# A two-layer cross-attention decoder on eight cores: the first attention by chunks over two shared banks, context products moved and partly unsplit, all orders written out

## The chip, the cores and the metric

One Trainium2 chip, all eight NeuronCores. The batch of 32 is divided, four sequences a core; the cores run the same program and don't talk to each other. The time is device microseconds of the slowest core. Engines: TensorE (PE), VectorE (DVE), ScalarE (ACT), GpSimd (POOL), and the DMA queues, most of them fed by SyncE (SP).

## The reference

`x` and `ctx` are (32, 64, 512). Four residual steps, all in fp32:

```python
# layer 0, linear attention, 8 heads of 64; channels are the 64 positions of the sequence
qh, kh, vh = (einsum('bcn,oc->bon', t, W) for (t, W) in ((ln(x), Wq), (ctx, Wk), (ctx, Wv)))
qh = softmax(qh, axis=-2) * SCALE;  kh = softmax(kh, axis=-1)
context = einsum('bhdn,bhen->bhde', kh, vh)
out = einsum('bhde,bhdn->bhen', context, qh)
out = einsum('bcn,oc->bon', out, Wo) + bo
x = x + out / norm(out, axis=1) * g * sqrt(64)
# layer 0, FFN: 8 rank-16 experts, softmax router, on ln(x)
x = x + 2 * einsum('bshr,hor,bsh->bso', low, B, 8 * softmax(ln(x) @ Wr.T + br))
# layer 1, grouped attention: 32 query heads, 8 key/value heads of 128
kv = concat([ctx, ln(x)], axis=1)
q = rms(ln(x) @ Wq);  k = rms(kv @ Wk);  v = kv @ Wv
x = x + softmax(q @ k.T / sqrt(128)) @ v @ Wo
# layer 1, FFN with int weights scaled by blocks of 32
x = x + x @ ((w_q - 128) * scales).T
```

## The kernel before, in words

A core holds its four sequences as two pairs `p` of 128 rows. Every engine runs a list of named steps, `PE_ORDER`, `ACT_ORDER`, `POOL_ORDER`, `DVE_ORDER`; `in_order` calls them one after another, and they wait for each other by semaphores alone. A step name carries its indices: `project_k:1.2` is pair 1, chunk 2. After the lists, a loop over `i` from 4 to 13 issues the steady attention steps in one fixed order, and the lists `PE_END` and its like close. `i` counts (group, pair): 8 key/value groups times 2 pairs.

*First attention.* For pair `p` and chunk `j` of 128 channels, `project_k` and `project_q` (lines 363 and 352) make two fp32 products with 64 contraction rows each, one per sequence `b`. VectorE takes maxima and subtracts, ScalarE takes the exponential, VectorE sums, GpSimd normalises q. `transpose_k` (381) and `transpose_q` (372) then transpose column block `j` over all four chunks `c`, so the first of them waits for the last exponential of its pair. All `transpose_k` write the bank `tkp` and all `transpose_q` the bank `tqp`; ScalarE's `copy_k` and `copy_q` (675, 669) empty it before the next. `context` (393) multiplies by the transposed context, 512 columns a product, into `gmp`. `value_output` (402) makes Wv times Wo per head; `mix` (412) puts it onto the copied context; `scale_mix` divides by the key sums; `output` (422) applies it to the queries. Then norm (`sum_squares`, `inverse_norm`, `widen`, `widen_norm`), residual, FFN (`transpose_y`, `router_and_low`, `transpose_low`, `ffn_output`), second norm, `transpose_z`, and the split of z into the latents `latent_t`.

*Split products.* In the second layer each fp32 operand is held as a high part, copied to fp32r by ScalarE, and a low part, the difference. `three_products` (1351 to 1353) makes high x high, high x low and low x high. The keys and values of the context don't depend on the first layer: `context_project:g` makes them for group `g` (24 products of 256 columns) from weights that ScalarE (770) and VectorE (1174) split in two stages, in memory shared with `w_o[1]`; four raw buffers, refilled as `ckv_low` permits. `context_evacuate`, `context_values`, `context_root`, `context_scale` and `context_keys` finish them.

*Second attention*, per `i`: `keys_values`, `queries`, their RMS scaling (square on ScalarE 835, sum on VectorE 1223, root on GpSimd 979 and 980, scale on VectorE 1230), transposes, `scores`, softmax, `transpose_probs`, `attend`, `output_project`. Weights for the next group are split in quarters: `kq_high` (ScalarE, 805) and `kq_low` (GpSimd, 973), `wo_high` (817) and `wo_low` (1198). SP loads them in one queue, each load waiting for the low part of the group whose buffer it takes. At the end come the last FFN's column sums, `transpose_u` and `last_ffn`.

## Time and profile before

| | |
|---|---|
| median of 3 runs | 287.91 us (287.05 to 287.99) |
| profiled execution | 287.59 us |
| its span on the slowest core (core 5) | 285.5 us |
| spans of the eight cores | 281.9 to 285.5 us |
| busy: PE, ACT, DVE, POOL | 260.1, 195.2, 194.6, 160.4 us |
| DMA | 31.0 MB, mean 109 GB/s |

### The profile page before, as it was taken

To read this page: it belongs to the slowest core of one execution; us is meant where nothing else is said; L and a number is where in the kernel's file an instruction comes from. 1 tells how busy PE (TensorE), PEld (TensorE's weight loads), DVE (VectorE), ACT (ScalarE), POOL (GpSimd) and SP (SyncE) were. 2 spreads that over 40 slices of the span, in tenths; PEclk is the share of its full clock that TensorE was granted. 3 is DMA by queue.
4 is the path that set the end of the run, shared out by engine and by line. 5 is a ranking of instruction groups with operands and counts; after the bars stand their busy time and mean duration, and the time that the engine had idled before them with its cause. 6 is when DMAs were issued, how large, how long until landed. Compare 5 with 4: busy or idle time off the path is not lost.

```text
span 285.5 us, 4775 instructions; the slowest of 8 cores (281.9 to 285.5 us)
## 1 busy us (share of the span) xinstructions
PE 260.1 (91%) x1558; PEld 203.3 (71%) x1558; DVE 194.6 (68%) x358; ACT 195.2 (68%) x506; POOL 160.4 (56%) x182
## 2 busy tenths in 40 slices
PE   0697888889999799999999999999999999999895
PEld 0233335347666687998898888988898889887774
DVE  0479766886645877578778675857675767787563
ACT  2257576775777674899977878787878787777320
POOL 1100640167407754898897868776877686412830
PEclk9999899999999999999999999999999999999999
DMA  5980002008020273126451454235514520832001
GB/s 123 273 285 20 0 3 73 1 0 291 5 76 0 75 245 126 34 90 216 143 158 34 178 184 171 75 125 187 180 21 168 187 73 2 243 128 73 0 3 73
DMA packets 9529, 31.01 MB, mean 109 GB/s; under 512 B 1568, under 2 KB 1824, under 8 KB 9504
## 3 DMA queue, kind: packets, MB, share of 16 engines
q1 hardware_dynamic: 9216, 30.17, 32.0%
q10 hardware_dynamic: 288, 0.52, 0.8%
q8 instruction: 13, 0.21, 0.3%
q14 instruction: 12, 0.10, 0.1%
HBM read 30.17 MB, written 0.52 MB: 108 GB/s over the span
## 4 chain that ended last, share of the span: by engine, by line
PE 52%; ACT 4%; DVE 2%; issue 2%; POOL 2%; ACTq 0%; DVEq 0%
PE tqp L1351 5%; PE tqp L1353 5%; PE tqp L1352 5%; PE op L1351 5%; PE op L1352 5%; PE op L1353 5%; PE kp L564 5%; PE qp L576 2%; PE kp L548 2%; PE gmp L1353 2%; PE gmp L1352 2%; PE gmp L1351 2%; PE qp L1351 2%; PE qp L1353 2%; PE qp L1352 2%
## 5 line engine op out<-in xcount | busy, mean ns | idle before, releaser
L973 POOL TENSOR_TENSOR l_wkq<-raw_kq,l_wkq 128x768 fp32r<-128x768 f32 x32 | 58.8, 1845 | 11.9 <-ACT l_wkq L805 11.9
L933 POOL TENSOR_TENSOR qn<-qn,qrec 128x1024 f32<-128x1024 f32 x8 | 15.3, 1910 | 26.4 <-DVE qrec L1089 26.4
L859 ACT ACTIVATE p_exp<-kp,bias 128x128 f32<-128x128 f32 x64 | 22.8, 370 | 9.0 <-DVE bias L1240 9.0
L805 ACT ACTIVATE l_wkq<-raw_kq 128x768 fp32r<-128x768 f32 x32 | 26.9, 844 | 0.2
L1351 PE MATMUL tqp<-l_wo,oT 128*128 128x512 f32 x64 | 26.5, 415 | 0.5 <-issue 0.5
L1351 PE MATMUL op<-l_wkq,latent_t 128*128 128x512 f32 x64 | 26.5, 414 | 0.1
L1352 PE MATMUL op<-l_wkq,latent_t 128*128 128x512 f32 x64 | 25.3, 395 | 0.0
L1353 PE MATMUL tqp<-l_wo,oT 128*128 128x512 f32 x64 | 25.2, 394 | 0.0
L1353 PE MATMUL op<-l_wkq,latent_t 128*128 128x512 f32 x64 | 25.2, 394 | 0.0
L1352 PE MATMUL tqp<-l_wo,oT 128*128 128x512 f32 x64 | 24.9, 389 | 0.0
L1223 DVE TENSOR_REDUCE q_ss<-q_sq 128x4 f32<-128x512 f32 x16 | 10.9, 683 | 19.1 <-ACT q_sq L835 19.1
L998 POOL TENSOR_TENSOR p_norm<-p_exp,prec 128x512 f32<-128x512 f32 x16 | 19.8, 1238 | 7.4 <-DVE prec L1246 7.4
L363 PE MATMUL kp<-cn,l_wk 64*128 64x512 f32 x32 | 13.8, 856 | 9.4 <-DMA l_wk<-in_l_wk 6.8
L702 ACT ACTIVATE kexp<-kp,knmax 128x512 f32<-128x512 f32 x16 | 10.9, 685 | 12.3 <-DVE knmax L1069 12.1
L1351 PE MATMUL gmp<-l_wkq,latent_t 128*128 128x256 f32 x64 | 18.7, 293 | 0.0
L1069 DVE TENSOR_REDUCE knmax<-kp 128x2 f32<-128x1024 f32 x8 | 9.7, 1216 | 12.6 <-PE kp L363 12.6
L1353 PE MATMUL gmp<-l_wkq,latent_t 128*128 128x256 f32 x64 | 18.2, 285 | 0.0
L1352 PE MATMUL gmp<-l_wkq,latent_t 128*128 128x256 f32 x64 | 18.1, 283 | 0.0
L564 PEld LDWEIGHTS kp<-kT_all,l_qT 128*128 128x128 f32 x128 | 16.3, 191 | 1.6 <-issue 0.7
L564 PE MATMUL kp<-kT_all,l_qT 128*128 128x128 f32 x128 | 17.0, 276 | 0.3 <-issue 0.3
L980 POOL TENSOR_TENSOR q_r<-q_ms,consts 128x4 f32<-128x4 f32 x16 | 16.5, 1034 | 1.3
L979 POOL TENSOR_TENSOR q_ms<-q_ss,consts 128x4 f32<-128x4 f32 x16 | 7.3, 459 | 17.0 <-DVE q_ss L1223 17.0
(223 smaller groups left out, 815.4 us busy)
## 6 DMA issues: line engine op xcount, KB each, us to landing
raw_kq<-in_l_w SPq DMA_DIRECT2D x16, 768.0 KB, 4.9
raw_kv<-in_l_w SPq DMA_DIRECT2D x8, 512.0 KB, 8.3
obuf<-in_l_w SPq DMA_DIRECT2D x8, 512.0 KB, 4.9
raw_wo<-in_l_w SPq DMA_DIRECT2D x8, 512.0 KB, 3.8
raw_kq<-in_f_wq SPq DMA_DIRECT2D x3, 256.0 KB, 4.9
raw_kq<-in_f_sc SPq DMA_DIRECT2D x3, 256.0 KB, 5.6
cn<-in_ctx SPq DMA_DIRECT2D x2, 256.0 KB, 6.3
xres<-in_x SPq DMA_DIRECT2D x2, 256.0 KB, 7.2
```

The source lines that it names most:

```text
L363: nc.tensor.matmul(kp[b], wk_raw[rows(b), j * P:(j + 1) * P], cn[p][rows(b), :], start=True, stop=True).then_inc(S["k_proj"], 1)
L564: mm = nc.tensor.matmul(sp_[:, at:at + P], qT[:, b, half * P:(half + 1) * P], keys(i, b), start=True, stop=True)
L702: nc.scalar.activation(kexp[b][:, j, :], kp[b], ACT.Exp, bias=knmax[:, p, b, j:j + 1], accum_out=ksum[:, p, b, j:j + 1]).then_inc(S["k_exp ...
L805: nc.scalar.activation(kq(group, 0, q * KQ_PIECE, KQ_PIECE), raw_piece(raw_kq, q, KQ_PIECE), ACT.Copy).then_inc(S["kq_high"], 1)
L859: last = nc.scalar.activation(pe_[:, a, :], sp_[:, a * P:(a + 1) * P], ACT.Exp, bias=bias[:, a:a + 1], scale=L1_SCALE, accum_out=psum_[:, ...
L933: nc.gpsimd.tensor_tensor(heads(qn[:, :, j, :]), heads(qn[:, :, j, :]), spread(qrec[:, p, :, j, :], L0_DH), ALU.mult).then_inc(S["q_norm"], 1)
L973: nc.gpsimd.tensor_tensor(kq(group, 1, q * KQ_PIECE, KQ_PIECE), raw_piece(raw_kq, q, KQ_PIECE), plain(kq(group, 0, q * KQ_PIECE, KQ_PIECE) ...
L980: return nc.gpsimd.tensor_tensor(root[:], mean[:], consts[:, 0:n], ALU.pow)
L998: nc.gpsimd.tensor_tensor(pn[:], pe_[:], spread(prec[:], P), ALU.mult).then_inc(S["p_normed"], 1)
L1351: nc.tensor.matmul(out, stationary[0], moving[0], start=first, stop=False)
L1352: nc.tensor.matmul(out, stationary[0], moving[1], start=False, stop=False)
L1353: return nc.tensor.matmul(out, stationary[1], moving[0], start=False, stop=last)
```

## The change

All four orders are written out to their end, 16 steps of the second attention included, and differ everywhere; the loops over `i` go. An extract of PE's (the other three change in the same way):

```diff
 PE_ORDER = """
-    project_k:0.0 project_k:0.1 project_q:0.0 value_output project_k:0.2 project_q:0.1 project_k:0.3 project_q:0.2
-    transpose_k:0.0.0 transpose_k:0.0.1 project_k:1.0 project_q:0.3 transpose_k:0.1.0 transpose_k:0.1.1 context:0.0
...
+    project_k:0.0 project_q:0.0 value_output project_k:0.1 project_q:0.1 transpose_k:0.0.0 transpose_k:0.0.1
+    context_project:0 context:0.0 project_q:0.2 project_k:0.2 context_keys:0 transpose_k:0.1.0 transpose_k:0.1.1
+    context_project:1 project_q:0.3 project_k:0.3 transpose_q:0.0.0 transpose_q:0.0.1 context:0.1 transpose_k:0.2.0
+    transpose_k:0.2.1 project_q:1.0 transpose_q:0.1.0 transpose_q:0.1.1 context:0.2 transpose_k:0.3.0
+    transpose_k:0.3.1 project_k:1.0 project_q:1.1 context_keys:1 transpose_q:0.2.0 transpose_q:0.2.1 context:0.3
+    project_k:1.1 transpose_k:1.0.0 transpose_k:1.0.1 mix:0 transpose_q:0.3.0 transpose_q:0.3.1 project_q:1.2
+    project_k:1.2 output:0 project_k:1.3 project_q:1.3 transpose_k:1.1.0 transpose_k:1.1.1 context_project:2
...
+    router_and_low:0 transpose_q:1.2.1 transpose_q:1.3.0 mix:1 transpose_q:1.3.1 transpose_low:0 output:1
+    ffn_output:0 sum_squares:1 context_project:5 widen_norm:1 transpose_z:0 transpose_y:1 context_keys:4
+    context_keys:5 router_and_low:1 context_project:6 transpose_low:1 ffn_output:1 context_project:7 queries:0
+    keys_values:0 transpose_z:1 context_keys:6 context_keys:7 keys_values:1 queries:1 transpose_keys:0
+    transpose_queries:0 keys_values:2 scores:0 queries:2 transpose_queries:1 transpose_keys:1 keys_values:3
+    transpose_probs:0 scores:1 queries:3 transpose_keys:2 transpose_queries:2 attend:0 transpose_probs:1 scores:2
+    transpose_queries:3 transpose_keys:3 keys_values:4 attend:1 queries:4 output_project:0 keys_values:5 scores:3
...
+    output_project:4 attend:5 transpose_queries:8 transpose_keys:8 scores:7 transpose_probs:6 queries:9
+    keys_values:10 transpose_keys:9 output_project:5 queries:10 transpose_queries:9 attend:6 scores:8
+    transpose_probs:7 transpose_keys:10 keys_values:11 queries:11 output_project:6 scores:9 transpose_queries:10
...
+    scores:15 transpose_probs:14 output_project:13 attend:14 column_sums:0 column_sums:1 transpose_probs:15
+    output_project:14 attend:15 column_sums:2 transpose_u:0 column_sums:3 output_project:15 last_ffn:0
+    transpose_u:1 last_ffn:1
```

Of `DVE_ORDER` the part up to `scale_mix:0` matters here:

```diff
+    layer_stats:0 normalise:0 max_k:0.0 max_q:0.0 subtract_q:0.0 max_k:0.1 max_q:0.1 subtract_q:0.1 sum_q:0.0
+    qk_weights sum_q:0.1 reciprocal_q:0.0 reciprocal_q:0.1 context_values:0 context_scale:0 max_q:0.2 max_k:0.2
+    subtract_q:0.2 layer_stats:1 all_ones weights:2 max_q:0.3 subtract_q:0.3 normalise:1 max_k:0.3 context_values:1
+    sum_q:0.2 max_q:1.0 reciprocal_q:0.2 subtract_q:1.0 context_scale:1 max_k:1.0 max_q:1.1 sum_q:0.3
+    reciprocal_k:0 reciprocal_q:0.3 max_k:1.1 subtract_q:1.1 scale_mix:0 context_low max_q:1.2 max_k:1.2
```

Banks, loads and products:

```diff
-        context_banks = kp, [query_banks[0], query_banks[1], tqp]
+        transpose_banks, mix_banks, chain_bank = [tkp, tqp], [op0, gmp], kp
+        context_banks = [op0] * 4 + query_banks * 2
...
+            load_x(0)
             load_c(0)
-            load_x(0)
...
+            load_context_weights(0)
+            load_context_weights(1)
...
-            for group in range(RAW_STAGES + 1):
+            for group in range(2, L1_KV):
                 load_context_weights(group)
-            sp.wait_ge(S["q_proj"], 2 * HC * HP)
-            sp.wait_ge(S["k_proj"], 2 * HC * HP)
...
+            pe.wait_ge(S["ones_ready"], 1)
+            for _ in range(WARM_PRODUCTS):
+                nc.tensor.matmul(gmp[:, 0:P], same_batch[:], same_batch[:], start=True, stop=True)
...
             def transpose_k(p, j, b):
-                if j == 0:
-                    pe.wait_ge(S["k_exp"], at_pair(p, HC - 1, b) + 1)
-                at_least(pe, S["kt_copied"], at_pair(p, j, b))
+                pe.wait_ge(S["k_exp"], at_pair(p, j, b) + 1)
+                if p == 0 and j == 1:
+                    pe.wait_ge(S["kt_copied"], b + 1)
+                at_least(pe, S["qt_copied"], at_pair(p, j, b) - 3)
                 for c in range(HC):
-                    mm = nc.tensor.transpose(tkp[:, c * P:(c + 1) * P], kexp[b][:, c, j * P:(j + 1) * P], ident[:])
+                    mm = nc.tensor.transpose(transpose_banks[b][:, c * P:(c + 1) * P],
+                                             kexp[:, b, j, c * P:(c + 1) * P], ident[:])
...
-                for b in range(2):
-                    mm = nc.tensor.matmul(gmp[rows(b), :], cT[p][:, j, (1 - b) * SEQ:(2 - b) * SEQ], kT[j % 2][b][:],
-                                          start=(j == 0), stop=(j == HC - 1))
+                for c in range(HC):
+                    for b in range(2):
+                        mm = nc.tensor.matmul(gmp[rows(b), j * P:(j + 1) * P],
+                                              cT[:, p, c, (1 - b) * SEQ:(2 - b) * SEQ],
+                                              kT[j % 2][b][:, c * P:(c + 1) * P], start=(c == 0), stop=(c == HC - 1))
...
                 for c in range(HC):
-                    for b in range(2):
-                        mm = nc.tensor.matmul(mix_banks[b][:, c * P:(c + 1) * P], gsb[rows(b), c * P:(c + 1) * P],
-                                              wvo[rows(b), c * P:(c + 1) * P], start=True, stop=True)
+                    for r in range(2):
+                        for b in range(2):
+                            mm = nc.tensor.matmul(mix_banks[b][rows(r), c * SEQ:(c + 1) * SEQ],
+                                                  gsb[rows(b), c * P + r * SEQ:c * P + (r + 1) * SEQ],
+                                                  wvo[rows(b), (2 * c + r) * SEQ:(2 * c + r + 1) * SEQ],
...
+                        if group < WHOLE_GROUPS:
+                            mm = nc.tensor.matmul(context_kv(group)[:, p, :], cT[:, p, c, :],
+                                                  raw_kv[group][:, c * 256:(c + 1) * 256], start=(c == 0),
+                                                  stop=(c == HC - 1))
...
-                pe.wait_ge(S["ut_split"], k + 1)
...
+                pe.wait_ge(S["ut_high"], k + 1)
+                for u_part, w_parts in ((0, (0, 1)), (1, (0,))):
+                    if u_part == 1:
+                        pe.wait_ge(S["ut_split"], k + 1)
```

`WARM_PRODUCTS` is 9 and `WHOLE_GROUPS` 2. `value_output` likewise fills both halves of the partitions (16 products of 64 columns for 8), so that `scale_value_output` needs two copies for four, and `scale_mix` two products on VectorE for four. `context_low` moves from GpSimd to VectorE as one instruction. All eight raw context weights have buffers of their own, and memory is laid out anew so that they, the low parts and `w_o` share one place. `context_project:0` waits for `wvo_ready`, 1 for the keys copy of 0, 2 for `o_stored`, since they share the bank `op`.

## Rows read from the trace of the kernel before

**Rows 1.** The page: busy time, share of the span, instructions.
```profile
PE 260.1 (91%) x1558; PEld 203.3 (71%) x1558; DVE 194.6 (68%) x358; ACT 195.2 (68%) x506; POOL 160.4 (56%) x182
```

**Rows 2.** Windows: length, busy (instructions) of PE, PEld, DVE, ACT, POOL, granted clock, DMA share, GB/s.
```profile
6.77:57.66 50.89, 41.89 (x184) 17.96 (x185) 37.05 (x47) 31.12 (x63) 10.32 (x9) 0.97 0.30 93
57.66:113.56 55.90, 50.90 (x357) 38.76 (x355) 37.71 (x74) 37.22 (x86) 31.02 (x37) 1.00 0.30 104
22.90:31.00 8.10, 6.42 (x24) 2.79 (x24) 6.61 (x8) 4.54 (x8) 1.90 (x1) 0.79 0.00 0
120.00:240.00 120.00, 119.74 (x741) 105.85 (x740) 84.44 (x170) 97.79 (x282) 95.87 (x96) 1.00 0.40 132
240.00:285.50 45.50, 41.14 (x231) 34.42 (x230) 30.55 (x59) 21.93 (x62) 16.62 (x25) 1.00 0.26 82
```

**Rows 3.** Waits of PE: total us, times, longest.
```profile
PE kp L363 <- DMA l_wk<-in_l_wk: 6.8, 1, 6.8
PE tkp L381 <- ACT kT L675: 3.6, 5, 0.8
PE tqp L372 <- ACT qT L669: 3.4, 7, 0.7
```

**Rows 4.** Timeline of PE, projections: start, length, line, tiles, records.
```profile
6.77 2.08 PE L363 MATMUL kp<-cn,l_wk 64*128 64x512 f32 x4 [6.77 <-DMA l_wk<-in_l_wk]
...
28.29 1.92 PE L352 MATMUL qp<-l_wq,xn 64*128 64x512 f32 x4
...
45.25 1.13 PE L363 MATMUL kp<-cn,l_wk 64*128 64x512 f32 x4
```

**Rows 5.** Timeline of PE: context, mix, split context product, FFN output.
```profile
38.31 1.08 PE L393 MATMUL gmp<-kT,cT 128*64 128x512 f32 x4
...
47.11 0.27 PE L412 MATMUL op<-l_wvo,gsb 64*128 64x128 f32 x1
...
47.22 0.27 PE L412 MATMUL op<-l_wvo,gsb 64*128 64x128 f32 x1
...
66.72 0.36 PE L1351 MATMUL qp<-l_wo,context_t 128*128 128x256 f32 x1
...
72.44 0.28 PE L1353 MATMUL qp<-l_wo,context_t 128*128 128x256 f32 x1
...
92.40 1.10 PE L470 MATMUL kp<-ffn_out,lowT 128*128 128x512 f32 x2
```

**Rows 6.** Timeline of PE: second output product and second transpose of z.
```profile
84.95 3.65 PE L422 MATMUL op<-qT,mT 128*64 128x512 f32 x16
...
113.56 0.66 PE L476 MATMUL kp<-ident,normalised 128*128 128x128 f32 x4 [0.34 <-ACT normalised L757]
```

**Rows 7.** Groups of VectorE: busy us, mean ns, idle before.
```profile
L1174 DVE TENSOR_TENSOR l_wo<-raw_kv,l_wo 128x1024 fp32r<-128x1024 f32 x8 | 11.7, 1477 | 3.4 <-ACT l_wo L770 3.4
...
L1069 DVE TENSOR_REDUCE knmax<-kp 128x2 f32<-128x1024 f32 x8 | 9.7, 1216 | 12.6 <-PE kp L363 12.6
```

**Rows 8.** Groups of ScalarE, VectorE and GpSimd: weight copy, chain of the queries.
```profile
L805 ACT ACTIVATE l_wkq<-raw_kq 128x768 fp32r<-128x768 f32 x32 | 26.9, 844 | 0.2
...
L835 ACT ACTIVATE q_sq<-op 128x512 f32<-128x512 f32 x16 | 9.6, 598 | 3.0 <-PE op L1353 2.4
...
L1223 DVE TENSOR_REDUCE q_ss<-q_sq 128x4 f32<-128x512 f32 x16 | 10.9, 683 | 19.1 <-ACT q_sq L835 19.1
...
L980 POOL TENSOR_TENSOR q_r<-q_ms,consts 128x4 f32<-128x4 f32 x16 | 16.5, 1034 | 1.3
...
L979 POOL TENSOR_TENSOR q_ms<-q_ss,consts 128x4 f32<-128x4 f32 x16 | 7.3, 459 | 17.0 <-DVE q_ss L1223 17.0
```

**Rows 9.** Timeline of PE in a steady step.
```profile
145.62 0.27 PE L541 MATMUL tkp<-ident,ks 128*128 128x128 f32 x1
145.73 0.60 PE L548 MATMUL kp<-ident,qs 128*128 128x128 f32 x4
...
148.97 1.05 PE L564 MATMUL kp<-kT_all,l_qT 128*128 128x128 f32 x8
```

More of the change, by code:

```diff
@@ new lines @@
+    scores:6 attend:4 transpose_queries:7 queries:8 transpose_probs:5 keys_values:9 transpose_keys:7
+    output_project:4 attend:5 transpose_queries:8 transpose_keys:8 scores:7 transpose_probs:6 queries:9
+    keys_values:10 transpose_keys:9 output_project:5 queries:10 transpose_queries:9 attend:6 scores:8
+    transpose_probs:7 transpose_keys:10 keys_values:11 queries:11 output_project:6 scores:9 transpose_queries:10
+    keys_values:12 transpose_keys:11 attend:7 transpose_probs:8 transpose_queries:11 queries:12 scores:10
@@ new lines @@
+    output_project:7 attend:8 transpose_probs:9 transpose_keys:12 keys_values:13 scores:11 transpose_queries:12
+    queries:13 output_project:8 attend:9 transpose_keys:13 transpose_probs:10 keys_values:14 output_project:9
+    scores:12 attend:10 transpose_queries:13 transpose_probs:11 queries:14 keys_values:15 scores:13 attend:11
+    transpose_keys:14 transpose_probs:12 output_project:10 transpose_queries:14 queries:15 output_project:11
+    attend:12 scores:14 transpose_keys:15 transpose_queries:15 transpose_probs:13 output_project:12 attend:13
@@ L400, in value_output @@
                 for c in range(HC):
[L401 to L403 removed]
+                    for half in range(2):
+                        for r, bank in ((0, gmp), (1, op0)):
+                            last = nc.tensor.matmul(bank[rows(half), c * L0_DH:(c + 1) * L0_DH], wv_raw[rows(r), c, :],
+                                                    wo_raw[rows(r), c, :], start=True, stop=True)
                 last.then_inc(S["wvo_done"], 1)
@@ L617, in column_sums @@
                 for part in range(2):
-                    mm = nc.tensor.matmul(sums[:], ones[:], f1_w[part][:, c, :], start=(c == 0 and part == 0),
+                    mm = nc.tensor.matmul(sums, ones[:], f1_w[part][:, c, :], start=(c == 0 and part == 0),
                                           stop=(c == HC - 1 and part == 1))
@@ L646, in _ @@
             in_order(PE_ORDER, steps)
-            for i in range(RAMP, ATTENTION_STEPS - TAIL):
-                keys_values(i)
-                transpose_keys(i - 1)
-                transpose_queries(i - 1)
-                queries(i)
-                scores(i - 1)
-                transpose_probs(i - 2)
-                output_project(i - 3)
-                attend(i - 2)
-            in_order(PE_END, steps)
         @block.scalar
```

510 lines of the change are left out of this document (240 added, 270 removed).

## The prediction

> **What bounds the kernel now.** I read the page first: TensorE (PE) is busy for 260.1 of 285.5 us [rows 1], so the time is PE's work plus the 25.4 us in which it stands. Then I cut the span where the work changes [rows 2]. PE stands 6.8 us before its first product, 9.0 us (50.89 less 41.89) up to the end of the first output product, 5.0 us from there to the transpose of the second pair's normalised z, 0.3 us in the 120 us of steady attention, and 4.4 us at the end. The steady part is thus PE's own work without holes, and reordering can only lose there. What can be won is in the first 114 us.
>
> The list of waits names those holes [rows 3]: the load of the first weights (6.8), then twelve waits of 0.3 to 0.8 us of the two transposes for ScalarE's copy out of the one bank that each has (3.6 and 3.4); the rest of the 14.0 us is waits for exponentials, for the FFN chain and for subtractions.
>
> A second loss hides inside busy time. One projection step (two products, four records) takes 2.08 us at 6.77 and 1.92 at 28.29, but 1.13 at 45.25 [rows 4]. PE is then at 1.2 instead of 2.4 GHz. The granted clock shows it only for the stretch 22.90 to 31.00, at 0.79 [rows 2]; before that it reads 1.00 although the durations are those of the lower level. The nine projections before 30.15 use 16.4 us; at 1.06 a step (45.25 to the next start) they would use 9.5. With the value-output product (1.0 for 0.5) and one group of transposes this makes 7.8 us at the lower level's expense. It ended only after PE had worked nearly without pause from 11.1 to 20.4, and came back after two halts of 0.8.
>
> **The change, part by part.**
>
> *Products on constants first.* Nine 128x128 fp32 products on the ones matrix stand at PE's head. The matrix is ready at about 2.7. At the lower level a product costs about 0.43 (an fp32 product of 512 columns takes 1.10 at the higher level [rows 5], a quarter of that is 0.27, twice it 0.55; pure columns give 0.43): 9 x 0.43 is 3.9 us, ending about 6.6, just before the first weights land at 6.77. The first wait covers it, so its cost is 0; it would add at most 9 x 0.55 - 4.0 = 1 us. It should bring the first projections to 1.1. I leave 1.0 us of the 7.8 in place for dips in the gaps of 7 to 15 us: -6.8.
> The Trainium skill (TensorE: Matmul & The Clock Gate, the HAM clock gate) says that the half clock is the default, that activity lifts it and that idleness brings it back; by that the filler works only if what follows keeps PE active. The trace agrees on the fall at 25 to 31.
>
> *Loads reordered.* x before ctx puts the first layer's statistics ahead; the first key projection now waits for ctx as second load, behind l_wk: 0 to 1.5 us later, I take +0.7. The eight context weight loads no longer wait on one another, and nothing on PE waited for them before.
>
> *Chunk by chunk, two banks.* Transposes take chunk j as soon as its exponential is there, instead of all four, and banks alternate with b. That removes the copy waits (7.0 in all) and lets transposes run back to back: a lone group of four costs 0.66 [rows 6], in a run 0.11 each, 0.44 [rows 9]. About half of 32 groups stand alone now, some 6 of them will no longer: -1.3.
>
> *The context product.* A step was four records of 512 columns in 1.01 (38.31 to the next piece at 39.31) [rows 5]; it becomes 16 records of 128. In the mix, two records on different parts of the array start every 0.11 us (47.11 and 47.22) [rows 5]. If the b pair still overlaps: 8 x 0.11 = 0.88, so 8 steps give -1.0. If not: 1.76, +6.0. The old step overlapped (four times 0.43 would be 1.7), so I take -1.0.
> *Mix and value-output* have twice the records at half the columns: 0 if the array sets the pace, +0.9 each if 0.055 per record is a floor; three of them, I take +0.9 in all.
> The Trainium skill (TensorE: Matmul & The Clock Gate, step-by-step) gives about 62 ns of sequencer time for a product without hardware decoding. The mix row's 55 ns per record is nearer to no such limit; with 62 ns, context, mix and value-output together would come out about 3 us above my terms.
>
> *Two groups whole.* Groups 0 and 1 of the context products become 8 fp32 products of 256 columns. Split, two groups took 66.72 to 72.56, 2.92 each [rows 5]. Whole, a product is 0.43 (columns of the 1.10 row without its tail) to 0.55: 3.4 to 4.4 a group. I take 3.5: +1.2 for both. In exchange they need no splitting (1.2 to 1.5 us of VectorE per group [rows 7], and a copy on ScalarE), so they can start as soon as the weights are there, near 15 us instead of 66.7, and fill holes.
>
> *VectorE as the next bound.* In the new order VectorE must do 22 full reductions or subtractions of 1.22 [rows 7], 26.8, and about 7 us of small work before the mix is scaled. Starting near 6.5 that ends not before 40.5; the mix is scaled at 49.8 now. So VectorE allows a gain there but not more than 9 us. Walking the new PE order with these durations, PE stands some 3 to 4 us between 7 and 50 instead of 9.
>
> *The chain of the second pair.* From the end of output:1 (84.95 + 3.6) to transpose_z at 113.56 is 25 us [rows 6]: norm, residual, router, FFN, second norm, all dependent. This doesn't get shorter. In the new order PE has between them ffn_output:0 and 1 (1.8), sum_squares (0.9), context products 5, 6 and 7 (8.7), router_and_low:1 (1.1), four groups of transposes (1.8) and queries:0 with keys_values:0 (2.8 + 1.46): 18.5 us. So 5 to 6.5 us of idleness come here where 3 were. Front waits in all: 3.5 + 1 + 5.5 = 10.0 for 14.0, hence -4.0.
>
> *All orders unrolled.* Now a steady step is fixed, and the chain square, sum, root, scale of the queries (0.60 + 0.68 + 0.46 + 1.03, and for the scaling as much as for the sum, 0.68: 3.45, with hand-offs about 4) [rows 8] has 6.4 us of other PE work before its transpose. In the new order transpose_queries:3 follows queries:3 after transpose_keys, transpose_queries:2, attend, transpose_probs, scores: 0.11 + 0.44 + 0.71 + 0.44 + 0.88 = 2.6 us; queries:3 itself comes 3.3 us behind queries:2; queries:10 and 11 come 4.3 and 4.0 us behind their predecessors (four transposes and a queries product take 3.24, so the product 2.80, and a transpose is 0.11 [rows 9]; keys_values is half a split context group, 1.46 [rows 5]; scores are 8 records of 0.11). That is 0.7 + 1.4 + two times 0 to 0.5. Some was idle already in that area. I take +1.5, bounds 0.5 and 4. Elsewhere distances are 5.5 us or more. ScalarE's weight pieces come in runs of up to four; 81% busy there [rows 2], it should absorb them.
>
> *The end.* last_ffn waits for the high half only, but its second call now follows transpose_u:1 at once and waits 0.8 for ScalarE; the column sums cover the last softmax (1.1 idle now): -0.3.
>
> **Sum** against the profiled execution: -6.8 + 0.7 - 1.3 - 1.0 + 0.9 + 1.2 - 4.0 + 1.5 - 0.3 = -9.1; span 285.5 to 276.4. That execution took 287.59, 2.09 beyond its span, and the median is 287.91; so 278.5, and 278.8 against the median, within what is told apart. I forecast 278.5.
>
> **Rivals.**
> 1. *The clock does not hold* (chance 0.15): the filler runs but PE, waiting for VectorE between 8 and 15 us, falls back to 1.2 GHz as it did at 25 [rows 2, 4]. Then the 6.8 is not won, less about 2 by better order: 283. This is also the case in which that edit doesn't do what it says.
> 2. *VectorE and the second pair's chain hold the front* (0.17): early products merely turn one hole into another; the waits stay at 14 and only part of the cold time counts. 282 to 283.
> 3. *The tiled context product doesn't overlap* (0.06): +7.0 on PE, 285.
> 4. *Slower: the irregular order starves the steady part* (0.11). Bursts of up to four weight pieces on ScalarE (0.84 each [rows 8], up to 3.4 us) delay the square or the probabilities' copy; the query chain is then late at each group. Against it: ScalarE stands a fifth of the time there. For it: nothing but PE's work was visible, so any lateness counts in full. At 1.5 us in eight groups it is +12: 290. It decides from 9 us of PE idleness between transpose_z:1 and the end of scores:15.
> 5. *Better than the sum* (0.06): walked without hand-offs PE stands only 2 us early, and the whole is 273.
> The forecast itself, 276 to 281, has 0.45.
>
> **Range and chances.** The likeliest case alone spans 276 to 281. The outer range takes in rivals 1 to 3, and the lower bound of 5: 272.5 to 285.5. Only rival 4 and extremes lie outside. A difference within 0.3% can't be told from none. Faster: the forecast, rivals 1, 2, 3 and 5, less 0.05 for those of 2 and 3 that end within 0.9 us of the time before, 0.84; same 0.05; slower, rival 4, 0.11.
>
> **What would show it.** Right: first projections 1.1 us long from the start; no waits of the transposes for copies over 2 us in all; context records 0.055 apart; first output product beginning between 44 and 50; a hole of 4 to 7 us before the second transpose_z, at 98 to 104; PE idle under 3 us from 120 to 240. Wrong: projections at 2.0, granted clock below 1 after 7 us, context steps of 1.7, or PE below 97% in steady attention.

## The result and the profile after

The changed kernel takes 283.88 us (median of 4 runs, 283.47 to 284.89); the kernel before took 287.79 beside it (287.05 to 287.99). The ratio is 0.9874, 95% interval 0.9843 to 0.9906: 3.9 us faster, forecast were 9.4. The profiled execution took 284.02 us, its span is 282.0 (before 285.5). Now and then an execution is slow; here and below the ratios leave such executions out while the medians are over all, which lifts those of a2, a3, f1 and h1 by 0.1 to 0.3 us.

The page of the changed kernel, busy time by engine [rows 1]:
```profile
PE 259.9 (92%) x1704; PEld 214.3 (76%) x1704; DVE 191.8 (68%) x353; ACT 187.1 (66%) x501; POOL 150.6 (53%) x180
```
PE stands 22.1 us instead of 25.4, and 4.2 of its busy time are the products on constants. Without these it works for 255.7 us instead of 260.1, and does nothing of use for 26.3 instead of 25.4. Windows of the changed kernel, columns as in [rows 2]:
```profile
8.79:80.22 71.43, 70.93 (x586) 49.28 (x586) 59.01 (x87) 54.70 (x124) 22.89 (x24) 1.00 0.33 105
80.22:107.33 27.11, 22.15 (x134) 19.22 (x134) 14.68 (x35) 15.05 (x37) 17.75 (x26) 0.87 0.30 98
107.33:140.00 32.67, 26.14 (x162) 23.06 (x162) 19.27 (x39) 23.01 (x69) 25.45 (x28) 0.95 0.37 111
140.00:240.00 100.00, 98.82 (x609) 87.78 (x608) 70.34 (x134) 73.84 (x219) 68.91 (x71) 1.00 0.37 122
240.00:282.00 42.00, 37.61 (x201) 30.96 (x199) 27.18 (x52) 19.02 (x53) 14.49 (x22) 0.99 0.27 89
```
The front has become solid: 0.5 us of idleness in the 71 us up to the end of the second output product. Behind it PE stands 5.0 us up to transpose_z:1, 6.5 to 140 and 1.2 to 240, and in the first two of these windows the clock is below 1. The same stretches of the kernel before:
```profile
6.77:88.60 81.83, 70.71 (x381) 37.11 (x381) 56.65 (x84) 51.60 (x104) 26.76 (x25) 0.98 0.28 90
88.60:113.56 24.96, 22.07 (x160) 19.60 (x159) 18.11 (x36) 16.74 (x44) 14.58 (x22) 1.00 0.36 127
113.56:140.00 26.44, 26.18 (x181) 23.38 (x182) 18.37 (x40) 24.66 (x75) 23.82 (x29) 1.00 0.36 111
```
There the ramp into the attention ran with 0.3 us of idleness at the full clock. Timeline of PE, changed kernel, against [rows 4 to 6]:
```profile
2.78 4.21 PE L377 MATMUL gmp<-same_batch 128*128 128x128 f32 x18 [2.78 <-DVE same_batch L1084]
8.79 2.08 PE L398 MATMUL kp<-cn,l_wk 64*128 64x512 f32 x4 [1.80 <-DMA cn<-in_ctx]
...
15.15 1.13 PE L387 MATMUL qp<-l_wq,xn 64*128 64x512 f32 x4
...
17.14 3.62 PE L556 MATMUL op<-raw_kv,cT 128*128 128x256 f32 x16
...
76.57 3.65 PE L467 MATMUL op<-qT,mT 128*64 128x512 f32 x16 [0.34 <-DVE mT L1128]
...
89.38 0.66 PE L521 MATMUL kp<-ident,normalised 128*128 128x128 f32 x4 [3.24 <-ACT normalised L823]
91.00 1.12 PE L494 MATMUL kp<-ident,normalised 128*128 128x128 f32 x4 [0.97 <-ACT normalised L798]
...
107.33 0.66 PE L521 MATMUL kp<-ident,normalised 128*128 128x128 f32 x4
...
110.42 0.53 PE L1363 MATMUL gmp<-l_wkq,latent_t 128*128 128x256 f32 x1 [2.00 <-DVE ks L1248]
```
The filler ends at 6.99, then PE halts 1.80 us for ctx, and the first projections run at 2.08: the full clock is there at 15.15 (before: at 22.99, lost again by 26.93, and for good after 30). The second output product comes 8.4 us earlier than at 84.95 [rows 6], transpose_z:1 only 6.2. The clock behind it, changed kernel (the granted clock is the third number from the end):
```profile
90.00:94.00 4.00, 3.03 (x14) 2.77 (x14) 1.07 (x2) 3.15 (x6) 4.00 (x4) 0.50 0.70 251
94.00:98.00 4.00, 4.00 (x25) 4.00 (x24) 2.42 (x6) 1.54 (x5) 3.16 (x2) 0.65 0.57 197
110.00:114.00 4.00, 3.58 (x15) 3.45 (x16) 0.87 (x2) 1.70 (x6) 3.64 (x3) 0.57 0.31 68
```
0.50 is 1.2 GHz. The clock fell behind the halts of 3.24 and 0.97 us, and once more behind the 2.00 us at 110.42. The prediction's "granted clock below 1 after 7 us" and "projections at 2.0", two of its signs of being wrong, are both here. The longest waits of PE in the changed kernel [rows 3]:
```profile
PE op L1363 <- DVE qs L1261: 3.3, 3, 1.2
PE kp L521 <- ACT normalised L823: 3.2, 1, 3.2
PE gmp L377 <- DVE same_batch L1084: 2.8, 1, 2.8
PE gmp L1363 <- DVE ks L1248: 2.0, 1, 2.0
PE kp L398 <- DMA cn<-in_ctx: 1.8, 1, 1.8
PE qp L1363 <- DVE pT L1282: 1.6, 1, 1.6
PE kp L494 <- ACT normalised L798: 1.0, 1, 1.0
```
The twelve waits for copies are gone. New are those for scaled queries and keys (qs, ks) in the ramp, where the kernel before still had context groups 5, 6 and 7 between the attention's steps.

### The profile page after: what moved, and what is told of

The parts are those of the page before. It is cut to its first block, busy times and chain, and to the rows that moved or that the text cites. A ratio compares the mean times of both kernels' runs of the same rounds, so it can differ in the third digit from the quotient of the medians.

```text
span 282.0 us, 5089 instructions; the slowest of 8 cores (278.7 to 282.0 us)
## 1 busy us (share of the span) xinstructions
PE 259.9 (92%) x1704; PEld 214.3 (76%) x1704; DVE 191.8 (68%) x353; ACT 187.1 (66%) x501; POOL 150.6 (53%) x180
## 4 chain that ended last, share of the span: by engine, by line
PE 80%; DVE 5%; POOL 5%; ACT 4%; issue 3%; DMA 2%; SPq 0%; POOLq 0%; ACTq 0%; DVEq 0%
PE tqp L1363 6%; PE op L1363 5%; PE op L1364 5%; PE op L1365 5%; PE tqp L1365 5%; PE tqp L1364 5%; PE kp L626 4%; PE kp L398 3%; PE qp L1363 3%; PE qp L1365 3%; PE qp L387 3%; PE qp L1364 3%; PE op L467 3%; PE op L556 2%; PE gmp L433 2%
## 5 line engine op out<-in xcount | busy, mean ns | idle before, releaser
L865 ACT ACTIVATE l_wkq<-raw_kq 128x768 fp32r<-128x768 f32 x32 | 25.8, 839 | 2.5 <-DMA raw_kq<-in_l_w 2.5
L1034 POOL TENSOR_TENSOR p_norm<-p_exp,prec 128x512 f32<-128x512 f32 x16 | 16.6, 1040 | 17.5 <-DVE prec L1277 17.4
L1364 PE MATMUL op<-l_wkq,latent_t 128*128 128x512 f32 x64 | 25.4, 397 | 0.0
L1363 PE MATMUL gmp<-l_wkq,latent_t 128*128 128x256 f32 x64 | 19.6, 306 | 2.0 <-DVE ks L1248 2.0
L1016 POOL TENSOR_TENSOR q_r<-q_ms,consts 128x4 f32<-128x4 f32 x16 | 18.9, 1184 | 1.3
L1365 PE MATMUL gmp<-l_wkq,latent_t 128*128 128x256 f32 x64 | 18.6, 291 | 0.0
L1364 PE MATMUL gmp<-l_wkq,latent_t 128*128 128x256 f32 x64 | 18.6, 290 | 0.0
L1261 DVE TENSOR_TENSOR qs<-op,q_r 128x512 f32<-128x512 f32 x16 | 11.0, 687 | 9.8 <-POOL q_r L1016 9.8
L1015 POOL TENSOR_TENSOR q_ms<-q_ss,consts 128x4 f32<-128x4 f32 x16 | 5.5, 344 | 22.0 <-DVE q_ss L1254 21.8
L932 ACT ACTIVATE oT<-qp 128x512 fp32r<-128x512 f32 x16 | 9.6, 597 | 11.5 <-PE qp L1365 10.6
L1363 PEld LDWEIGHTS op<-l_wkq,latent_t 128*128 128x128 f32 x64 | 12.2, 191 | 6.1 <-DVE qs L1261 3.9
## 6 DMA issues: line engine op xcount, KB each, us to landing
raw_kv<-in_l_w SPq DMA_DIRECT2D x8, 512.0 KB, 10.4
```

The source lines that it names most:

```text
L865: nc.scalar.activation(kq(group, 0, q * KQ_PIECE, KQ_PIECE), raw_piece(raw_kq, q, KQ_PIECE), ACT.Copy).then_inc(S["kq_high"], 1)
L1016: return nc.gpsimd.tensor_tensor(root[:], mean[:], consts[:, 0:n], ALU.pow)
L1034: nc.gpsimd.tensor_tensor(pn[:], pe_[:], spread(prec[:], P), ALU.mult).then_inc(S["p_normed"], 1)
L1261: nc.vector.tensor_tensor(qs[:].rearrange("p (h d) -> p h d", h=GROUP), qp.rearrange("p (h d) -> p h d", h=GROUP), spread(q_r[:], P), ALU. ...
L1363: nc.tensor.matmul(out, stationary[0], moving[0], start=first, stop=False)
L1364: nc.tensor.matmul(out, stationary[0], moving[1], start=False, stop=False)
```

## The experiments

My theory after the traces: the changed order uses up five of eight context groups ahead of the second output product (before: two), so the second pair's chain and the ramp lack cover; PE halts there and the clock falls twice. The rivals: the new order of the attention loses the time; or a queue of one engine does. Ratios are to the kernel before, run beside each. Medians:

| run | us | ratio, 95% interval |
|---|---|---|
| changed kernel | 283.88 | 0.9874 (0.9843 to 0.9906) |
| a1, no filler | 283.34 | 0.9862 (0.9829 to 0.9895) |
| a2, 16 products | 283.08 | 0.9844 (0.9813 to 0.9874) |
| a3, ctx loaded first | 286.15 | 0.9938 (0.9907 to 0.9969) |
| a4, clock kept | 281.90 | 0.9808 (0.9776 to 0.9840) |
| b1, two groups back | 294.32 | 1.0253 (1.0222 to 1.0284) |
| b2, b1 with 16 products | 293.98 | 1.0234 (1.0204 to 1.0265) |
| c1, normalise_z:0 earlier | 283.69 | 0.9878 (0.9840 to 0.9916) |
| d1, before with filler | 286.71 | 0.9991 (0.9963 to 1.0018) |
| e1, earlier attention order | 281.58 | 0.9799 (0.9786 to 0.9813) |
| b3, group 7 later | 286.69 | 0.9973 (0.9955 to 0.9990) |
| b4, b3 with fillers | 283.58 | 0.9873 (0.9857 to 0.9888) |
| f1, a2 and a4 | 280.84 | 0.9771 (0.9753 to 0.9790) |
| h1, less work behind | 284.35 | 0.9896 (0.9875 to 0.9918) |
| h2, less work in front | 284.87 | 0.9919 (0.9891 to 0.9946) |
| g1, e1 with most of a2 and a4 | 278.64 | 0.9701 (0.9678 to 0.9724) |
| g2, g1 with a swap | 278.67 | 0.9704 (0.9682 to 0.9727) |
| i1, g1 with the new end | 282.36 | 0.9834 (0.9810 to 0.9858) |
| i2, i1 with group 7 later | 283.19 | 0.9865 (0.9842 to 0.9888) |

### The start: a1, a2, a3, d1

```diff
-WARM_PRODUCTS = 9
+WARM_PRODUCTS = 0     (a1; 16 in a2)
```

> The changed kernel without the nine products on the ones matrix at PE's head. Theory: they end at 7.0 us, PE then halts 1.8 us for ctx, and the first projections at 8.79 run at 1.2 GHz all the same (2.08 and 1.94 us); so leaving them out costs nothing: 283.9, within 0.5 us, projections still about 2.0 until about 15 us. Rival: the filler shortened the cold stretch (it ends at 15 here, at 22 in the kernel before); without it the projections stay cold until about 20, 3 to 4 us longer: 287.

> Sixteen filler products instead of nine, so that PE works until the ctx load lands at 8.8 us. Theory: the halt of 1.8 us before the first projection is what lost the clock; without it three projections and the value product run at 2.4 GHz, 2.8 us less of PE's time, of which 1.5 to 2.5 us reach the end: about 282. Rival: the clock does not rise from these products at all (operands are zeros and ones), projections stay at 2.0 and the time is 283.9 or 0.3 more.

a1 is level with the changed kernel: nine products are worth nothing here. ctx lands at another time in each execution, so places in two traces are best compared from the first key projection on. From there to the second output product it is 67.78 us in the changed kernel (8.79 to 76.57) and 67.77 in a1 (9.56 to 77.33). With 16 products the filler reaches the landing of ctx. Timeline of PE, a2:
```profile
2.78 5.68 PE L377 MATMUL gmp<-same_batch 128*128 128x128 f32 x32 [2.78 <-DVE same_batch L1084]
8.39 1.13 PE L398 MATMUL kp<-cn,l_wk 64*128 64x512 f32 x4
```
The first two projections run at the full clock, and the same distance is 66.30 us (8.39 to 74.69), 1.5 less. The median is 0.8 us lower; the intervals overlap, so by itself this is weak.

```diff
-            load_x(0)
             load_c(0)
+            load_x(0)     (a3)
```

> Only the order of the first two loads is turned back: ctx before x. Theory: the order of the change costs 2 us at the start (first projection at 8.79 instead of 6.77); with ctx first it starts at about 7.0, right behind the filler, at the full clock; the query projection waits for x a little. About 281.5. Rival: the first layer's statistics come later and the query path through VectorE then holds the front: 284 or more.

a3 was slower by 2.3. The first key projection starts earlier, but the first query projection then waits, as this wait of PE in a3 shows:
```profile
PE qp L387 <- DVE xn L1071: 3.8, 1, 3.8
```
Behind this halt the query projection takes 2.08 us, the lower clock, and the second output product starts at 78.89 instead of 76.57. So x first was right; the later start (2.0 us for an expected 0.7) buys the shorter query path.

d1 puts the nine products ahead of PE's first step in the kernel before, and nothing else.

> The kernel before with one part of the change alone: nine products of constants ahead of TensorE's first step. They end at 7.0, the first projection started at 6.8. Theory (products on constants give the clock back only if real work follows them without a gap): here no gap follows, so the first projections take 1.1 us instead of 2.1, but the waits of 2 to 3 us behind them halt TensorE again and the clock falls again; the time drops by 0 to 1.5 us, 286.4 to 287.8. Rival (the filler alone brings the full clock for good, so that the changed kernel's gain at the start is its work): 5 to 7 us less, 281 to 283.

Timeline of PE, d1:
```profile
7.75 1.13 PE L367 MATMUL kp<-cn,l_wk 64*128 64x512 f32 x4 [0.77 <-DMA l_wk<-in_l_wk]
11.12 2.74 PE L367 MATMUL kp<-cn,l_wk 64*128 64x512 f32 x4 [2.24 <-ACT kexp L706]
12.99 2.58 PE L356 MATMUL qp<-l_wq,xn 64*128 64x512 f32 x4
```
The first projection is warm, a wait of 2.24 follows, and the next are at the lower clock again. No measurable gain. The filler does start the clock, but a halt behind it can lose it again: the first projection behind nine products takes 1.13 us after a halt of 0.77 (d1) or 0.87 (a3), and 2.08 after 1.80 (changed kernel).

### The clock behind the second output product: a4, c1, f1

a4 issues 12 and 3 products on constants where PE waits, into a bank that is free, and 8 more ahead of keys_values:1:
```diff
-widen_norm:1 transpose_z:0 transpose_y:1
+widen_norm:1 idle_products:0.12 transpose_z:0 idle_products:0.3 transpose_y:1
```

> The changed kernel with extra products whose results nobody reads in PE's three holes: 12 after widen_norm:1, 3 before transpose_y:1, 8 before keys_values:1. Nothing else is changed, and they add only work. Theory: the fall of the granted clock to 0.5 at 90 to 97 us and again at 110 to 114 follows from these holes and costs 2.7 and 1.6 us of PE's time, most of it on the path: granted clock near 1.00 throughout, about 281. Rival: the second pair's chain sets the pace there whatever the clock: 283.9; or the extra products delay the chain: 285.

Window of a4 from the end of the second output product to transpose_z:1:
```profile
80.73:106.23 25.50, 23.16 (x164) 20.01 (x163) 15.42 (x35) 14.96 (x37) 17.87 (x26) 1.00 0.31 104
```
25.5 us instead of 27.1, at clock 1.00, with nothing but useless products added; transpose_z:0 starts as late behind the output product as before (12.8 us). So the two falls of the clock cost 2.0 us of the time, 1.6 of it in this window. That is less than half of the 4.3 us that the expectation had them cost PE; the rest did not reach the end.

c1 moves one step of ScalarE's order:
```diff
-context_evacuate:5 kq_high:0.1 kq_high:0.2 normalise_z:0 normalise_y:1
+normalise_z:0 context_evacuate:5 kq_high:0.1 kq_high:0.2 normalise_y:1
```

> The changed kernel with one step of ScalarE moved: normalise_z:0 ahead of context_evacuate:5 and two weight roundings. The factor that it needs is ready at 86.0, so the transposes that wait 3.2 us for it can start at 86.9 instead of 89.4. Theory (the hole is the second pair's chain through VectorE, GpSimd and ScalarE, whose next link, yr, is ready at 90.05 whatever TensorE does): the hole only moves in front of transpose_y:1, the time stays at 283.9 us within 0.6. Rival (the order of ScalarE is what opened the hole): 2.4 us of idleness and with it the clock fall of 2.7 us go, 279 to 281.5 us.

Timeline of PE, c1:
```profile
88.74 0.66 PE L521 MATMUL kp<-ident,normalised 128*128 128x128 f32 x4 [0.82 <-ACT normalised L823]
92.72 1.12 PE L494 MATMUL kp<-ident,normalised 128*128 128x128 f32 x4 [3.32 <-ACT normalised L798]
```
Here the output product starts 1.8 us later than in the changed kernel (78.35), with ctx. Counted from it, transpose_z:0 comes 2.4 us earlier and transpose_y:1 at 14.4 us as before. The hole moved from one transpose to the next and the time stayed: ScalarE's queue is not its cause, the chain behind it is.

> The changed kernel in its own order, with 16 products on constants at the start and the same idle products as in the run that kept the clock. Theory: the two gains add, 0.8 and 2.0 us, to 280.5 to 281.5 us. Rival (they share a gain, since the second pair's chain through the other engines sets the time behind the front): 281.9 us, no better than the idle products alone.

f1 came to 280.84, 3.0 under the changed kernel: 0.8 and 2.0 add.

### Cover given back: b1, b2, b3, b4

b1 moves context groups 3 and 4 behind the second output product, with their steps on all engines and their banks:
```diff
-widen_norm:0 context_project:3 transpose_q:1.1.0 transpose_q:1.1.1 context_project:4
+widen_norm:0 transpose_q:1.1.0 transpose_q:1.1.1
...
-sum_squares:1 context_project:5 widen_norm:1 transpose_z:0
+sum_squares:1 context_project:3 widen_norm:1 context_project:4 transpose_z:0
```

> The changed kernel with the context products of groups 3 and 4 (2.87 us each) moved from before the second output product to behind it, so that five groups instead of three lie in the second pair's chain. Theory (what the front won came back as idleness because the covers had been used up early): the second output product starts up to 5.7 us earlier than 76.6, the waits of 3.2 and 1.0 us behind it shrink to under 1.5 together, the granted clock stays at 1.00 between 80 and 107, the step keys_values:1 starts at 102 to 106 instead of 110.4, and the median is 278 to 280.5 us. Rival (VectorE, 92% busy before the second output product, holds the front, and the steady part sets the rest): the output product starts no earlier than 75, the idleness moves in front of it or into the ramp at 105 to 140, and the median is 283 to 284.5 us.

> As the kernel before it, with 16 products on constants instead of 9, so that they reach to the landing of the context and the first projections run at the full clock (1.1 us for each group of four records, as in the run with 16 products). Theory: another 1 us less than with the two groups moved alone, 277 to 279.5 us. Rival (the start is not on the path, since the front's end is set by VectorE): no difference from the two groups moved alone, within 0.4 us.

Both theories missed by 14 us or more, the rival of b1 by 10. Timeline of PE, b1:
```profile
68.88 1.11 PE L492 MATMUL kp<-ident,normalised 128*128 128x128 f32 x4 [3.77 <-ACT normalised L796]
...
97.54 1.12 PE L492 MATMUL kp<-ident,normalised 128*128 128x128 f32 x4 [5.25 <-ACT normalised L796]
```
Groups 3 and 4 had covered the first pair's chain; without them PE halts 3.77 us ahead of transpose_y:0, and the output product comes later (79.12), not earlier. Behind it, my order put the splitting of group 5's weights (1.83 us on VectorE, at 91.03) ahead of the residual that the second pair waits for. My theory in its first form, that these two groups were spent too early, fails at its first step, the earlier output product. How much of the 10 us behind it is my order on VectorE stays open; b2's 0.3 us less tells nothing more.

b3 moves group 7 alone behind transpose_z:1; b4 is b3 with the fillers.
```diff
-context_project:7 queries:0 keys_values:0 transpose_z:1 context_keys:6 context_keys:7 keys_values:1
+queries:0 keys_values:0 transpose_z:1 context_keys:6 context_project:7 keys_values:1
```

> The changed kernel with one context product alone, that of group 7, moved from ahead of queries:0 to behind transpose_z:1, where TensorE waits 2.0 us for the first scaled keys, with its steps on the other engines moved accordingly. Theory (each group is worth what wait it covers where it stands): the second transpose_z comes up to 2.9 us earlier than 107.3 (its factor is ready at 103.4), keys_values:1 at 108.5 to 109.5 instead of 110.4 without the clock fall of 1.6 us behind it; 280.5 to 282.5 us. Rival (the weight roundings for the next group, which need the buffer of group 7's weights and so start later, hold the ramp): new waits of 2 us or more for l_wkq at keys_values:2 or queries:2, 284 to 288 us.

> The same, with 16 products on constants at the start and 12 and 3 products on constants between widen_norm:1 and transpose_y:1. Theory: the clock stays at 1.00 and 2.5 to 4 us of cold excess go as well, 277.5 to 280 us. Rival (clock falls lie beside waits for other engines and cost nothing of their own): as the kernel with the one product moved, within 0.5 us.

b3 is 2.8 us slower than the changed kernel. Its transpose_z:1 came at 104.96 (107.33), but with 2.9 us of work moved behind it. GpSimd, b3, and what PE then waited for:
```profile
110.98 5.85 POOL L1009 TENSOR_TENSOR l_wkq<-raw_kq,l_wkq 128x768 fp32r<-128x768 f32 x3 [0.56 <-ACT l_wkq L865]
...
117.05 0.56 POOL L1016 TENSOR_TENSOR k_r<-k_ms,consts 128x1 f32<-128x1 f32 x1
```
```profile
118.14 0.55 PE L1363 MATMUL gmp<-l_wkq,latent_t 128*128 128x256 f32 x1 [4.36 <-DVE ks L1248]
```
The rounded weights of the next group need the buffers of group 7's, so three pieces (5.85 us) ran late and back to back, and the key factor k_r stood behind them in GpSimd's queue. b4 had transpose_z:1 at 101.31, 6.0 us ahead of the changed kernel, 2.9 of them the product moved behind it, and took 283.58: the other 3.1 were lost in the ramp. The fillers did not keep the clock there. Windows of b4, behind a wait of 4.3 us for ks:
```profile
112.00:116.00 4.00, 1.42 (x6) 1.45 (x7) 1.92 (x3) 1.81 (x4) 3.92 (x5) 0.69 0.57 197
116.00:120.00 4.00, 4.00 (x18) 3.81 (x18) 2.39 (x6) 2.42 (x7) 2.92 (x5) 0.50 0.44 130
```
So b3 and b4 price this placement with its queue and its clock fall; they don't show that no context product could cover the ramp. With k_r ahead of those three pieces in GpSimd's queue the wait might go; that was not run.

### Work taken away: h1, h2

Of the named groups only the first of four chunks is multiplied (the context keys and values of these groups are then wrong):
```diff
+                chunks = 1 if group in (5, 6, 7) else HC     (h1; (3, 4) in h2)
-                    for c in range(HC):
+                    for c in range(chunks):
```

> The changed kernel with three quarters of the context products of groups 5, 6 and 7 left out (only the first of four chunks is multiplied): 6.5 us less of TensorE's work behind the second output product, everything else in place. Theory (behind the second output product the chain of the second pair through VectorE, GpSimd and ScalarE sets the time, and these products only lie in its waits): the second transpose_z comes at most 3 us earlier than 107.3 and the time falls by 1 to 3.5 us, to 280.5 to 283. Rival (TensorE's work sets the time there): 6 us less, 277.5 to 278.5.

> The changed kernel with three quarters of the context products of groups 3 and 4 left out: 4.3 us less of TensorE's work ahead of the second output product, where TensorE is busy throughout. Theory (the products cover the first pair's chain, whose factor is ready at 68.1 and whose transposes run at 69.2): TensorE stands still by 3 to 4 us ahead of transpose_y:0, the second output product starts at 75.4 to 76.6, and the time changes by less than 1.2 us from 283.9. Rival (TensorE is the bound of the front): the output product starts at 72.3 and the time falls by 3 to 4.3 us.

Windows of h1 (end of the output product to transpose_z:1) and of h2 (first to second output product):
```profile
80.49:105.64 25.15, 16.99 (x80) 12.93 (x80) 14.93 (x35) 15.05 (x37) 16.21 (x26) 0.80 0.31 105
```
```profile
47.23:78.12 30.89, 27.86 (x243) 21.93 (x242) 23.09 (x40) 23.00 (x52) 12.41 (x13) 0.89 0.00 1
```
6.5 us less work behind, and no gain at all (284.35, where both theories had one): the stretch became 2.0 us shorter, PE stood 8.2 us of it, and keys_values:1 started at 110.06 for 110.42. 4.3 us less in front, and the second output product came 1.6 us later (78.12), with PE halted for 0.8 and 1.7 us and the clock at 0.84 between 60 and 70. Behind the output product PE's work does not set the time: a chain does, which PE's work only covers. In front h2 says less. PE stood 3.0 us between the two output products instead of 0.5 (47.47 to 76.57), but was busy for 27.9 with work that the changed kernel's 28.7 less 4.3 puts at 24.3; the difference is the half clock. Without that fall the output product might have come 1 to 2 us earlier than in the changed kernel, an estimate from these figures. What both runs show is that taking cover away also takes the clock.

### The order of the attention: e1, g1, g2, i1, i2

e1 keeps the front and sorts, on every engine, the steps behind the last context step by their order in the kernel before. PE's ramp, for example:
```diff
-keys_values:1 queries:1 transpose_keys:0 transpose_queries:0 keys_values:2 scores:0
+transpose_keys:0 transpose_queries:0 keys_values:1 queries:1 scores:0 keys_values:2
```

> The changed kernel with its front, and on every engine the steps behind the last context step (attention and end) put back into the relative order that they have in the kernel before. Theory (the ramp stalls because three of the context groups that lay in it before are used up, not because of the new order): the idleness between 107 and 140 stays at 5.5 to 8 us instead of 6.5, and the time is 283.9 or up to 3 us more. Rival (the irregular order of the steady part costs what the front gave, as one of the forecast's rivals had it): 1.5 to 4 us less, 280 to 282.4 us, with the waits for qs of 1.0 and 1.1 us gone.

Windows of e1:
```profile
107.81:140.00 32.19, 26.76 (x170) 23.08 (x170) 19.39 (x40) 23.51 (x72) 26.93 (x27) 1.00 0.33 107
140.00:240.00 100.00, 100.00 (x614) 88.90 (x613) 66.43 (x138) 79.12 (x217) 76.47 (x73) 1.00 0.39 132
```
281.58: the rival held for 2.3 us. The ramp stands 5.4 us instead of 6.5 and keeps the clock (1.00 for 0.95), and the 1.2 us of idleness in steady attention are gone. The 5.4 that stay, for 0.3 in the kernel before, are not the order's. That they come from the context groups missing there fits this, but no run put groups back and gained.

g1 is e1 with the 16 products and the 12 and 3 idle ones, without the 8 ahead of keys_values:1.

> The changed front with the earlier relative order of attention and end, 16 products on constants at the start and 12 and 3 idle products ahead of transpose_y:1: the two edits that gained 2.3 and 3.0 us each for themselves. If they are separate terms (an order stall, a clock fall) they add: 278 to 279 us. If the order's gain was the second clock fall at 110 to 114, which the idle products take away too, 280 to 280.8 us.

> The same with keys_values:2 ahead of scores:0 (and its step on VectorE ahead of the row maxima), so that its 1.4 us cover the wait of 1.6 us for the copied queries. Theory: 0.8 to 1.5 us less than without the swap. Rival (keys_values:2 then waits for its rounded weights, or for VectorE): no difference within 0.4 us.

g1 is the fastest version: 278.64. Its gain over the changed kernel, 5.2 (5.0 by the ratios), is close to the sum of f1's 3.0 and e1's 2.3 (5.1 by the ratios), so lost clock and order are in the main separate terms. The second fall of the clock is gone in e1 too, so its few tenths are counted in both. Windows of g1:
```profile
79.85:105.33 25.48, 23.16 (x164) 20.02 (x163) 15.41 (x35) 14.95 (x37) 15.96 (x25) 1.00 0.32 104
105.33:140.00 34.67, 29.21 (x181) 25.03 (x181) 21.52 (x44) 25.90 (x76) 29.29 (x30) 1.00 0.38 115
140.00:240.00 100.00, 100.00 (x621) 89.26 (x620) 65.89 (x136) 77.90 (x218) 75.17 (x74) 1.00 0.39 134
```
g2 filled the 1.7 us wait of scores:0 with keys_values:2, which then waited 1.9 us for ks itself: no difference.

i1 takes g1 with its last steps, from step 13 on, in the changed order; i2 moves group 7's product behind queries:0 and keys_values:0.

> As the run with the earlier order of the attention and both fillers (278.6 us), but with the last steps (from step 13 of the attention on) in the changed kernel's relative order. From the traces: between the last transpose of keys and TensorE's end the changed order took 26.6 us, the earlier one 27.5 to 28.0. Theory (the new order loses in the ramp and gains at the end): 0.7 to 1.4 us less, 277.2 to 277.9. Rival (the end's difference belongs to where its last steps start, not to their order): 278.6 within 0.4.

> The same, with the context product of group 7 moved two steps later, behind queries:0 and keys_values:0 and still ahead of the second transpose_z, and its steps on the other engines behind those of the first keys and queries. Theory (a product covers a wait only where another chain is already under way): the first keys' chain starts 2.9 us earlier, the wait of 1.6 us for the scaled keys goes, 276 to 276.8 us. Rival (the rounding of group 1's weights, which must wait until this product is done, then holds keys_values:2, as in the run that moved it further): 1 to 2 us more, 278.5 to 279.5.

i1 lost 3.7 us. Part is a new wait at the seam, PE in i1:
```profile
241.52 1.12 PE L620 MATMUL kp<-ident,qs 128*128 128x128 f32 x4 [2.26 <-DVE qs L1271]
```
An order joined from two has its own stalls, so i1 doesn't tell in which part of the attention e1's gain lies. i2, 0.8 us above i1, moved one wait onto another: 2.3 us for context_ks ahead of the attention.

## Why the prediction was wrong

Direction right, 5.5 us too much. The spans fell by 3.5 us where the sum had 9.1, and the two profiles say where the 5.6 are:

| term, us | forecast | measured |
|---|---|---|
| PE's work without the filler (clock, transposes, context, mix, whole groups) | -7.0 | -4.4 |
| start of the first projection | +0.7 | +2.0 |
| waits from there to transpose_z:1 | -4.0 | -8.5 |
| waits from there to 240 us | +1.5 | +7.4 |
| waits behind 240 us | -0.3 | 0 |

*The step that failed most: the waits of the ramp.* The forecast counted what the early context groups fill in front and put at nothing what they leave uncovered behind: only 1.5 us (4 at most) of new waits were allowed, and all for the order. PE stands 7.7 us from transpose_z:1 to 240 for 0.3 before. e1 gives back 2.3 us with the order; with it the ramp still stands 5.4. Of this miss 4.5 us were made good by a front better than forecast.

*Clock, -6.8: the second.* The projections did fall, from 26.0 us (13.8 and 12.2) to 20.0 (10.4 and 9.6, the busy sums of the two lines), but about 3 us at the lower clock stayed at the start, and two new falls came behind the output product. f1 prices what was left: 3.0 us, where 1.0 was allowed. The term came to about -4.8 (7.8 less 3.0). Rival 1 had the clock failing because PE waits for VectorE between 8 and 15 us; here it waited for ctx. The prediction had both halves, the filler's end at 6.6 and ctx landing later, and did not see the gap between them. It also forecast 5 to 6.5 us of idleness in the second pair's chain, and did not carry it on to the clock. The Trainium skill (TensorE: Matmul & The Clock Gate, the HAM clock gate) says that idleness brings the half clock back; the trace agrees, with 0.50 at 90 to 94 behind the halts of 3.24 and 0.97 us.

*Orders, +1.5:* as a price of the order alone e1 measures 2.3, within the bounds of 0.5 and 4. Named were transpose_queries:3 and queries:3, 10 and 11; the waits for scaled queries stand at queries:2, 3 and 11 (1.0 to 1.2 us each) and at that transpose (0.8). "PE idle under 3 us from 120 to 240" missed: the ramp alone stood 6.5 from 107 to 140.

*Front waits, 14.0 to 10.0:* they fell to 5.5 (0.5 before the end of the second output product, 5.0 behind it), 4.5 better than the term. But the gain isn't passed on:

| start of, us | before | changed | e1 | g1 |
|---|---|---|---|---|
| first key projection | 6.77 | 8.79 | 9.27 | 8.99 |
| second output product | 84.95 | 76.57 | 77.05 | 76.20 |
| transpose_y:1 | 102.08 | 91.00 | 91.67 | 90.64 |
| transpose_z:1 | 113.56 | 107.33 | 107.81 | 105.33 |
| third transpose of keys | 134.49 | 130.70 | 127.86 | 125.41 |
| end of PE | 282.26 | 278.60 | 276.31 | 273.33 |

Of 11.1 us at transpose_y:1, 6.2 are left at transpose_z:1 and 3.8 at the third transpose of keys. The work done differs too: at the second output product the changed kernel has five context groups behind it and the kernel before two, at transpose_z:1 eight and six, at the third transpose of keys both have all eight. So the lead there was larger than 8.4 us, and more was given back. This is rival 2's mechanism, priced at 282 to 283, one hole turned into another, but not its place: the waits of the front did not stay at 14, the hole came back in the ramp. h1 shows it for the stretch behind the output product; b3 and b4 fit it.

*Chain of the second pair:* 25 us, measured 27.1, and 25.5 with the clock kept. Its idleness was forecast at 5 to 6.5 and came to 5.0; it lies ahead of transpose_z:0 and transpose_y:1, not at 98 to 104.

*Start, +0.7:* 2.0. *Transposes, -1.3:* right (21.1 us busy, now 19.8; copy waits 7.0, now none). *Context product, -1.0:* the pairs overlap, but a step takes 0.95 to 1.02 for 1.01, so -0.3 at most; rival 3 is out. *Mix:* 32 records start within 0.48 us, where 16 took 0.89: a gain where a loss was allowed. *Whole groups, +1.2:* right, 3.6 each for 2.9. *End, -0.3:* 4.4 idle before and after, 0.

Runs price the mis-sized clock (+2.0) and order (+0.8), 2.8 of the 5.5. The rest is the net of a later start, a better front and a worse ramp, and is read from the profiles alone; which wait of the ramp is worth how much stays open, since the edits that shortened one (b3, g2, i2) opened another. That g1 lies where the forecast was is chance: it has no order stalls and no lost clock, and stands 5.5 us in the ramp that the forecast didn't know of.

## What to carry to other kernels

When filler work is moved into an early hole, walk the dependent chain that it used to cover, and ask of each new halt what it does to the clock as well as what it lasts. Do the same for the place that the filler work was taken from. A hole that no real work can fill may be worth filling with products on constants (2.0 us here), if they reach up to the next real product; ahead of a halt of 1.80 us they were worth nothing. Before rewriting an order by hand over all steps, try it separately from the edit that it comes with: 2.3 of the possible gain went back there.

## What the runs showed beyond the question

Small products on separate parts of the array go out faster than I had allowed. First and last records of a mix, changed kernel:
```profile
43.79 0.27 PE L455 MATMUL op<-l_wvo,gsb 64*64 64x64 f32 x1
...
44.27 0.22 PE L455 MATMUL gmp<-l_wvo,gsb 64*64 64x64 f32 x1
```
32 records start within 0.48 us, 15 ns apiece: sets of four, one on each part of the array, within 0.02 us, and a new set every 0.06. The Trainium skill (TensorE: Matmul & The Clock Gate, the HAM clock gate) gives about 25 ns from start to start as the least; across parts of the array the trace shows less, and the measurement decides. The Trainium skill (TensorE: Matmul & The Clock Gate, packing small matmuls) also gives about 4 ns from one tile of the array to the next; the trace agrees within its resolution, with 5 to 10 ns between the records of a set.

The same VectorE work is shorter in e1: 185.7 us of busy time for 191.8, with the same steps in another order. No run says why.
